# A layer of attention and quantized FFN on eight cores: where constants are set, how first rows, a Wv slab and residual rows are loaded, and where two transposes stand

### Which function is being tuned?

```python
def _L0_attn_ref(x, Wq, Wk, Wv, Wo):
    q, k, v = ...                                  # x @ W, 16 heads of 128
    scores = jnp.einsum('bthd,bshd->bhts', q, k)
    scores = scores * jnp.tril(jnp.ones((T, T)))   # masked scores are 0, not -inf
    attn = jax.nn.softmax(scores / T ** 0.5, axis=-1)
    out = jnp.einsum('bhts,bshd->bthd', attn, v).reshape(B, T, H * Dh)
    return out @ Wo

def _L0_ffn_ref(x, w13, w2, norm_w):
    xq = _quant_input(x)                           # a row over its largest value, rounded to 127 steps
    x1, x3 = jnp.split(jnp.einsum('bsd,fd->bsf', xq, w13), 2, axis=-1)
    gated = jnp.square(jax.nn.relu(x1)) * x3
    inner = _rmsnorm(gated, norm_w, NORM_EPS)
    return jnp.einsum('bsh,dh->bsd', _quant_input(inner), w2)

x = x + _L0_attn_ref(_layernorm(x), Wq, Wk, Wv, Wo)
x = x + _L0_ffn_ref(_layernorm(x), w13, w2, norm_w)
```

### Which lines change?

The constants are set by VectorE in place of GpSimd, and ScalarE does a first square root of a constant. Block 0 of x comes in four column pieces and the first Wv slab in four pieces, with a semaphore each; identity, masks and norm weights are asked for later, and the second wqk slab after the eighth projection tile. The S tile of each group moves into the first head of that group. Residual rows are loaded as whole 1 MB blocks into the buffers of the sum itself, in place of 256 KB pieces into two small buffers. The transposes of the last two row blocks of the second norm stand inside the first two tiles of FFN1.

```diff
-PRE[NB - 1].append(("S", 0, 0))
 ...
+        if _h % 4 == 0:
+            m.insert(1, ("S", _h // 4, 0))
 ...
-            if _h % 4 == 2:
-                m.append(("S", g + 1, 0))
 ...
     def sync_program(sy):
-        sy.dma_start(xin[0][:], xt_d[0:128, :]).then_inc(d_x[0], 16)
-        sy.dma_start(identf[:], id_d[:]).then_inc(d_const, 16)
-        sy.dma_start(masks[:], mask_d[:]).then_inc(d_const, 16)
-        sy.dma_start(nw[:], nw_d[:]).then_inc(d_const, 16)
+        for e in range(4):
+            sy.dma_start(xin[0][:, e * 512:e * 512 + 512], xt_d[0:128, e * 512:e * 512 + 512]
+                         ).then_inc(d_x0[e], 16)
         for b in range(1, NB):
             if b >= 3:
                 sy.wait_ge(a_xh, b - 2)
+            if b == 4:
+                sy.dma_start(identf[:], id_d[:]).then_inc(d_const, 16)
+                sy.dma_start(masks[:], mask_d[:]).then_inc(d_const, 16)
+                sy.dma_start(nw[:], nw_d[:]).then_inc(d_const, 16)
             sy.dma_start(xin[b % 3][:], xt_d[b * 128:(b + 1) * 128, :]).then_inc(d_x[b % 3], 16)
 
-        for n in range(NQB * 4):
-            tc, e = divmod(n, 4)
-            if n >= 2:
-                sy.wait_ge(v_wo, n - 1)
-            sy.dma_start(xres[n % 2][:], xt_d[tc * 128:(tc + 1) * 128, e * 512:(e + 1) * 512]
-                         ).then_inc(d_xres[n % 2], 16)
-            if e == 1 and tc >= 1:
-                sy.wait_ge(v_wo, 4 * tc)
-                sy.dma_start(x1sp_d[(tc - 1) * 128:tc * 128, :], x1s[(tc - 1) % 3][:]
-                             ).then_inc(d_sp[(tc - 1) % 3], 16)
 ...
+        sy.wait_ge(p_pj, max(last_index("K", H - 1), last_index("Q", H - 1)) + 1)
+        for tc in range(2):
+            sy.dma_start(x1s[tc][:], xt_d[tc * 128:(tc + 1) * 128, :]).then_inc(d_xr[tc], 16)
+        sy.wait_ge(p_s, H * NS)
+        sy.dma_start(x1s[2][:], xt_d[256:384, :]).then_inc(d_xr[2], 16)
+        for tc in range(NQB):
+            sy.wait_ge(v_wo, 4 * tc + 4)
+            sy.dma_start(x1sp_d[tc * 128:(tc + 1) * 128, :], x1s[tc % 3][:]).then_inc(d_sp[tc % 3], 16)
+            if tc + 3 < NQB:
+                sy.wait_ge(a_y, tc + 1)
+                sy.wait_ge(d_sp[tc % 3], 16 * (tc // 3 + 1))
+                sy.dma_start(x1s[tc % 3][:], xt_d[(tc + 3) * 128:(tc + 4) * 128, :]
+                             ).then_inc(d_xr[tc % 3], 16)
 ...
     def gpsimd_program(g):
         g.dma_start(identb[:], id_d[:]).then_inc(d_constb, 16)
-        g.dma_start(wv[:], wv_d[0]).then_inc(d_wv, 16)
+        for q in range(4):
+            g.dma_start(wv[:, q * 2048:(q + 1) * 2048],
+                        wv_d[0][:, q * 2048:(q + 1) * 2048]).then_inc(d_wv0[q], 16)
         g.dma_start(wqk[0][:], wqk_d[0]).then_inc(d_wqk[0], 16)
+        g.wait_ge(p_pj, 8)
         g.dma_start(wqk[1][:], wqk_d[1]).then_inc(d_wqk[1], 16)
-        g.memset(onesb[:], 1.0)
 ...
-        g.drain()
 ...
-        g.memset(cols[:, 126:128], 0.0).then_inc(g_const, 1)
 ...
             if kind == "V":
-                t.wait_ge(d_wv, 16 * (a + 1))
-                if a == 0:
+                if a > 0:
+                    t.wait_ge(d_wv, 16 * a)
+                else:
                     t.wait_ge(v_ev, 2 * b + 2)
                 for c in range(DC):
+                    if a == 0 and c % 4 == 0:
+                        t.wait_ge(d_wv0[c // 4], 16)
 ...
             elif kind == "S":
-                t.wait_ge(a_pj, n)
+                t.wait_ge(a_pj, last_index("V", a) + 1)
 ...
-            if tc >= 1:
+            if 1 <= tc < NQB - 1:
                 transposes2(tc - 1)
 ...
             if ti < 2:
-                t.wait_ge(v_wo, 4 * NQB)
+                t.wait_ge(v_wo, 4 * NQB - 2 + 2 * ti)
 ...
+                    if ti == 0 and x == 0 and c == 7:
+                        transposes2(NQB - 2)
+                    if ti == 1 and x == 1 and c == 7:
+                        transposes2(NQB - 1)
                 ins.then_inc(p_f, 1)
-            if ti == 0:
-                transposes2(NQB - 1)
 ...
     def scalar_program(s):
 ...
-        s.wait_ge(g_const, 1)
+        s.wait_ge(v_const, 1)
+        s.activation(cols[:, 124:125], epsc[:], AF.Sqrt)
 ...
     def vector_program(v):
-        v.wait_ge(g_const, 1)
-        v.wait_ge(d_const, 48)
-        v.tensor_tensor(nw2[:], nw[:], nw[:], op=MUL)
+        v.memset(epsc[:], EPS)
 ...
+        v.memset(cols[:, 126:128], 0.0).then_inc(v_const, 1)
 ...
-                v.wait_ge(d_xres[n % 2], 16 * (n // 2 + 1))
-                if e == 0 and tc >= 3:
-                    v.wait_ge(a_y, tc - 2)
-                    v.wait_ge(d_sp[tc % 3], 16 * (tc // 3))
-                v.tensor_tensor(x1[:, e * 512:e * 512 + 512], bank(n % 4), xres[n % 2][:],
-                                op=ADD).then_inc(v_wo, 1)
+                v.wait_ge(d_xr[tc % 3], 16 * (tc // 3 + 1))
+                v.tensor_tensor(x1[:, e * 512:e * 512 + 512], bank(n % 4),
+                                x1[:, e * 512:e * 512 + 512], op=ADD).then_inc(v_wo, 1)
```

More of the change, by code:

```diff
@@ L174, in build_program @@
     xq = [place(f"xq{i}", (140 + 4 * i) * KIB, D, BF16) for i in range(2)]
-    xres = [place(f"xres{i}", (202 + 2 * i) * KIB, 512, F32) for i in range(2)]
     arena = place("arena", 36 * KIB, FB * TQ, BF16)
@@ L205, in build_program @@
     d_x = [sem(f"d_x{i}") for i in range(3)]
+    d_wv0 = [sem(f"d_wv0{i}") for i in range(4)]
     d_wv = sem("d_wv")
+    d_x0 = [sem(f"d_x0{i}") for i in range(4)]
     d_wqk = [sem(f"d_wqk{i}") for i in range(2)]
     d_wo = [sem(f"d_wo{i}") for i in range(4)]
-    d_xres = [sem(f"d_xres{i}") for i in range(2)]
+    d_xr = [sem(f"d_xr{i}") for i in range(3)]
     d_sp = [sem(f"d_sp{i}") for i in range(3)]
@@ L214, in build_program @@
     d_out = [sem(f"d_out{i}") for i in range(4)]
-    g_const = sem("g_const")
     g_acc = sem("g_acc")
@@ L228, in build_program @@
     a_sd4 = sem("a_sd4")
+    v_const = sem("v_const")
     v_stat = sem("v_stat")
@@ L278, in sync_program @@
                 sy.wait_ge(a_xh, b - 2)
+            if b == 4:
+                sy.dma_start(identf[:], id_d[:]).then_inc(d_const, 16)
+                sy.dma_start(masks[:], mask_d[:]).then_inc(d_const, 16)
+                sy.dma_start(nw[:], nw_d[:]).then_inc(d_const, 16)
             sy.dma_start(xin[b % 3][:], xt_d[b * 128:(b + 1) * 128, :]).then_inc(d_x[b % 3], 16)
-        for n in range(NQB * 4):
-            tc, e = divmod(n, 4)
-            if n >= 2:
-                sy.wait_ge(v_wo, n - 1)
-            sy.dma_start(xres[n % 2][:], xt_d[tc * 128:(tc + 1) * 128, e * 512:(e + 1) * 512]
-                         ).then_inc(d_xres[n % 2], 16)
-            if e == 1 and tc >= 1:
-                sy.wait_ge(v_wo, 4 * tc)
-                sy.dma_start(x1sp_d[(tc - 1) * 128:tc * 128, :], x1s[(tc - 1) % 3][:]
-                             ).then_inc(d_sp[(tc - 1) % 3], 16)
-        sy.wait_ge(v_wo, 4 * NQB)
-        sy.dma_start(x1sp_d[(NQB - 1) * 128:NQB * 128, :], x1s[(NQB - 1) % 3][:]
-                     ).then_inc(d_sp[(NQB - 1) % 3], 16)
+        sy.wait_ge(p_pj, max(last_index("K", H - 1), last_index("Q", H - 1)) + 1)
[11 more added lines that the diff above has]
+                             ).then_inc(d_xr[tc % 3], 16)
         for i in range(3):
@@ L326, in gpsimd_program @@
         g.dma_start(identb[:], id_d[:]).then_inc(d_constb, 16)
-        g.dma_start(wv[:], wv_d[0]).then_inc(d_wv, 16)
+        for q in range(4):
+            g.dma_start(wv[:, q * 2048:(q + 1) * 2048],
+                        wv_d[0][:, q * 2048:(q + 1) * 2048]).then_inc(d_wv0[q], 16)
         g.dma_start(wqk[0][:], wqk_d[0]).then_inc(d_wqk[0], 16)
+        g.wait_ge(p_pj, 8)
         g.dma_start(wqk[1][:], wqk_d[1]).then_inc(d_wqk[1], 16)
-        g.memset(onesb[:], 1.0)
-        g.memset(onesf[:], 1.0)
-        g.memset(epsc[:], EPS)
-        g.memset(ind[:], 0.0)
-        g.drain()
[L335 to L339, removed]
-        g.memset(cols[:, 126:128], 0.0).then_inc(g_const, 1)
         g.wait_ge(p_pj, last_index("V", 0) + 1)
@@ L466, in tensor_program @@
         t.wait_ge(d_constb, 16)
-        t.wait_ge(g_const, 1)
+        t.wait_ge(v_const, 1)
         transposes1(0)
@@ L491, in tensor_program @@
                     if h % 4 == 0:
-                        t.wait_ge(a_pj, INDEX[("S", h // 4, 0)] + 1)
+                        t.wait_ge(a_pj, last_index("V", h // 4) + 1)
                 t.wait_ge(a_exp, K)
@@ L715, in vector_program @@
         lnx3 = lnx[:].rearrange("p (c w) -> p c w", w=T)
-        v.wait_ge(g_const, 1)
-        v.wait_ge(d_const, 48)
-        v.tensor_tensor(nw2[:], nw[:], nw[:], op=MUL)
+        v.memset(epsc[:], EPS)
+        v.memset(onesb[:], 1.0)
+        v.memset(onesf[:], 1.0)
+        v.memset(ind[:], 0.0)
+        v.drain()
+        for i in range(1, NQB):
+            v.memset(ind[:, i * 8:i * 8 + i], 1.0)
+        for j in range(NQB):
+            v.memset(cnt[:, j:j + 1], 128.0 * (NB - 2 - 2 * j))
+        v.drain()
```

(10 more changed lines are left out.)

### What did one profiled run look like?

The page is one execution under the profiler, slowest core; times in us unless marked ns, Lnnn a source line. Parts: engine busy times, 40 slices in busy tenths (PEclk is TensorE's granted clock), DMA queues, the critical chain, the costliest instruction groups (busy, mean ns, idle before and its releaser), DMA issues.

```text
span 1957.1 us, 24676 instructions; the slowest of 8 cores (1953.8 to 1957.1 us)
## 1 busy us (share of the span) xinstructions
PE 1825.4 (93%) x8901; PEld 847.5 (43%) x9076; DVE 679.7 (35%) x1073; ACT 422.7 (22%) x595; POOL 155.5 (8%) x197
## 2 busy tenths in 40 slices
PE   0899999999999999978999999999999997899999
PEld 0454444444444444434444444444444442244444
DVE  0750223222322233446742222222222257921001
ACT  0543333333333334313321111111111110000000
POOL 0000000000000000000012222222222210000000
PEclk9999999999999999998999999999999998999999
DMA  7535004210321044084445454575555408568512
GB/s 155 172 120 86 12 11 65 44 22 1 65 44 22 1 76 76 1 132 147 156 88 86 72 85 68 84 122 88 74 78 76 75 22 140 96 117 157 117 47 65
DMA packets 30068, 154.95 MB, mean 79 GB/s; under 512 B 3584, under 2 KB 3840, under 8 KB 16128
## 3 DMA queue, kind: packets, MB, share of 16 engines
q0 software_dynamic: 12240, 102.80, 34.3%
q1 hardware_dynamic: 17712, 50.56, 8.5%
HBM read 239.36 MB, written 16.78 MB: 131 GB/s over the span
## 4 chain that ended last, share of the span: by engine, by line
PE 84%; DVE 5%; issue 4%; DVEq 3%; ACT 3%; DMA 1%; POOL 0%; ACTq 0%; POOLq 0%; SPq 0%
PE PS L582 30%; PE PS L425 17%; PE PS L611 12%; PE PS L414 9%; PE PS L545 4%; PE PS L509 3%; PE PS L513 3%; DVEq L918 3%; DVE arena L919 2%; PE PS L496 2%; PE PS L494 2%; ACT xhat L654 1%; PE PS L462 1%; DMA xres<-xt 1%; ACT eb L671 0%
## 5 line engine op out<-in xcount | busy, mean ns | idle before, releaser
L582 PE MATMUL PS<-xqfm,slab 128*128 128x512 bf16 x2759 | 608.2, 381 | 4.1 <-DVE sbc L906 0.9
L582 PEld LDWEIGHTS PS<-xqfm,slab 128*128 128x128 bf16 x2816 | 275.7, 98 | 335.9 <-issue 6.0
L425 PE MATMUL PS<-lnx,wqk 128*128 128x512 bf16 x1500 | 354.8, 384 | 1.7
L611 PE MATMUL PS<-w2s,arena 128*128 128x512 bf16 x1380 | 318.3, 384 | 17.8 <-DVE arena L919 7.8
L414 PE MATMUL PS<-wv_sb,lnx 128*128 128x512 bf16 x998 | 230.4, 380 | 1.5
L671 ACT ACTIVATE eb<-PS 128x1024 bf16<-128x1024 f32 (+1 forms) x192 | 155.5, 810 | 338.1 <-DVE PS L784 226.9
L784 DVE TENSOR_TENSOR PS<-PS,masks_sb 128x256 f32<-128x256 f32 x128 | 55.4, 433 | 495.6 <-PE PS L496 495.6
L425 PEld LDWEIGHTS PS<-lnx,wqk 128*128 128x128 bf16 x1536 | 151.0, 99 | 175.3 <-issue 8.1
L611 PEld LDWEIGHTS PS<-w2s,arena 128*128 128x128 bf16 x1408 | 134.9, 98 | 201.1 <-issue 53.6
L859 DVE TENSOR_TENSOR ut<-PS,rt 128x512 f32<-128x512 f32 x88 | 60.8, 691 | 423.5 <-PE PS L582 423.5
L700 ACT ACTIVATE rt<-PS 128x512 f32<-128x512 f32 x88 | 52.5, 597 | 511.4 <-PE PS L582 511.4
(11 more groups left out here) (100 smaller groups left out, 911.1 us busy)
## 6 DMA issues: line engine op xcount, KB each, us to landing
slab<-w POOLq DMA_DIRECT2D x44, 1024.0 KB, 10.9
w2s<-w POOLq DMA_DIRECT2D x16, 1408.0 KB, 14.2
xin<-xt SPq DMA_DIRECT2D x16, 1024.0 KB, 6.5
wqk<-wqk POOLq DMA_DIRECT2D x16, 1024.0 KB, 11.3
wv_sb<-wv POOLq DMA_DIRECT2D x4, 2048.0 KB, 18.2
xres<-xt SPq DMA_DIRECT2D x32, 256.0 KB, 3.1
wo<-wo POOLq DMA_DIRECT2D x4, 2048.0 KB, 16.7
x1sp<-x1s SPq DMA_DIRECT2D x8, 1024.0 KB, 5.2
```

The source lines that it names most:

```text
L425: ins = t.matmul(bank(pb), wqk[a % 2][:, w0 + c * 128:w0 + c * 128 + 128], lnx[:, c * T + b * 512:c * T + b * 512 + 512], start=(c == 0), ...
L582: ins = t.matmul(bank(b0 + x), slab[fb % 4][:, x * D + c * 128:x * D + c * 128 + 128], xqfm[:, c * TQ + hf * 512:c * TQ + hf * 512 + 512], ...
L611: ins = t.matmul(bank(4 * (p % 2) + j), arena[:, f * TQ + hf * 512 + j * 128:f * TQ + hf * 512 + j * 128 + 128], w2s[pc % NW2][:, (f % 11) ...
```

### What were the times without the change?

| what | before |
|---|---|
| timed runs | 1960.36 and 2229.95 us |
| the profiled execution's own time | 1958.68 us |
| its span in the trace, slowest core | 1957.1 us |
| TensorE matmul busy | 1825.4 us (93%) |
| VectorE busy | 679.7 us (35%) |
| ScalarE busy | 422.7 us (22%) |
| GpSimd busy | 155.5 us (8%) |
| bytes moved | 154.95 MB, mean 79 GB/s |

### What did the forecast say?

The prediction took TensorE, busy 93% of the span, as the bound, with its idle time to win: 32 + 11.6 + 3.8 = 47 us off 1960, plus 2 to 3 us for heads, giving 1910 us, range 1898 to 1924.

### Faster or slower?

The kernel now needs 2.4% less time.

The kernel after the change takes 1914.1 us against 1960.5 us before: a ratio of 0.9763, with a 95% interval of 0.9752 to 0.9775, or 46 us less. (Some executions run longer with a lower clock on one die; all times are medians of the others.) The profiled execution took 1914.19 us, its span is 1912.6 us.

What follows compares the result with a forecast made beforehand.

Steps and rivals of the forecast that it cites:

- The drain on GpSimd held the start: Start of the kernel: every other engine waits for GpSimd's constants behind a 38.17 us drain; first V projection only at 58.03 us.
- The start gives 32 us: First stage: with constants off the drain, the first V projection begins at 26 us instead of 58, giving 32 us.
- most of the lead should hold: First stage: later rows of x land in 6.5 us each, two or three in flight, keeping most of the 32 us.
- its milder failure: First stage: rows of x pace it and leave 15 to 20 us of the 32.
- Residual rows, 8 us: Output projection: early residual blocks remove the 4.7 us wait on x1s and the first half of 6.9 us of transposes.
- The danger that was named: Residual blocks: each reload exposed behind the store of an equal block, 65 us more, 1975 us; chance of slower 0.02.
- Suffix sums, 3.8 us: Heads: suffix sums moved into the group's first head no longer wait for the evacuation just before them, saving 3.8 us.
- Better filled heads, 2 to 3 us: Heads: better filled gaps bring 2 to 3 us more, an estimate.
- Last transposes, 3.7 us: Second norm's last transposes, inside FFN1: matmuls ahead hide the last row's VectorE and ScalarE work, saving 3.7 us.

### Why was the prediction right, and where its terms were off?

The forecast was 1910 us, and 1914.1 was measured against 1960.5 before; the direction, the place (TensorE's idle time) and nearly the size came out. Term by term:

- **The drain on GpSimd held the start.** Right in kind. Every engine waited for constants that stood behind a 38 us drain. But with the constants alone moved to VectorE, the kernel took 1948.4 us: 12 us of 46. The transfers that were in flight during the drain then kept the second block of x from VectorE until 37 us.
- **The start gives 32 us, and "most of the lead should hold".** This is the term that was mis-sized: the first stage ended only 18.7 us earlier. The first V projection did begin 28 us earlier, at 29.7 us where 26 was said, but not for the reason given: the last piece of the Wv slab, estimated at 24 us, came only at 33.6, and what TensorE had waited for was the second block of x. Then the lead shrank. The forecast took 6.5 us for a block of x, a median over mostly quiet rows, although the two blocks that were in flight beside weight slabs in the kernel before had taken 30.8 and 38.9 us, their queue included, and landed 8.6 us apart. After the change a block took 10.2 us in the median, and the load of the fifth was 15 us of the chain; TensorE waited 2.5 and 4.0 us for the fourth and fifth and ran at a lower clock behind it. With 13 of the 16 blocks nearly left unloaded, the way from the first V to the first K projection was back at 19 to 21 us over the eight cores, against 24 to 28 after the change and 18 to 19 before. The prediction named this as its milder failure, rows of x that leave 15 to 20 us of the 32, and it is what happened.
- **Which load mattered.** The prediction did not price the loads apart. Undone one at a time, the later second wqk slab is worth 6.1 us and the three small loads moved behind the first blocks of x 4.1 us; cutting loads into pieces is worth nothing (without it the kernel took 1912.3 us).
- **Residual rows, 8 us.** Right in mechanism, too small: with the 256 KB pieces put back the kernel took 12.7 us more. The two waits came to 10.1 us, and the granted clock was 0.73 around the second, which the waits of the profile do not show. The danger that was named, reloads exposed behind the stores for 65 us more, did not come: after the change VectorE's waits list none on these loads.
- **Suffix sums, 3.8 us.** Also too small: put back, they cost 8.3 us. The granted clock fell to 0.79 for 8 us after a tile of 56 narrow matmuls that stood in one stretch behind a wait; cut up between wide matmuls, it stays at 1.00.
- **Better filled heads, 2 to 3 us, an estimate.** Nothing is left for this term. The heads took 711.5 us before and 701.2 after, and with the suffix sums alone put back 710.9.
- **Last transposes, 3.7 us.** FFN1 took 4.6 us less from its first matmul to FFN2's, although 1.06 us of transposes moved into it. That agrees, but it was read from the traces only.

So two terms that were too small by some 9 us together (12.7 against 8, and 8.3 against 3.8) stood against one too large by 13 and one of 2 to 3 us that did not show. The causes were right, but that the sum came out this near is partly luck.

The main cause of the 46 us is TensorE's idle time taken away in three places. The first stage gives 18.7 us: 11.2 with the constants off GpSimd's drain, the rest with loads asked for in the order in which they are needed. The heads give 10.3 us, from the stops around the suffix sums and the low clock behind them. The output projection gives 11.1 us, from the late residual pieces and the low clock behind them. Effects of parts undone one at a time need not add up, so these shares are approximate.

### What carries over to other kernels?

Keep constants and drains off an engine that has just asked for large transfers; but when a wait of tens of microseconds at the start goes, ask what the same transfers will hold up next, and take the time of a load from a stretch where as much else is in flight. Order the first loads by who needs them first: here three small loads, 0.2 MB together, ahead of a block of x cost 4 us, and a slab asked for over 100 us before it was needed cost 6, while loads cut into pieces won nothing. Price a wait of TensorE with the lower clock behind it: here 10.1 us of listed waits cost 12.7 us, and about 5 us cost 8.3.

### What did the runs show of the hardware?

- The drain on GpSimd ended when GpSimd's own loads had landed: the later of the two wqk slabs asked for before it, at 3.3 us, took 38.9 us, and GpSimd's next instruction came at 42.5. A block of x landed at 42.4 us, so this trace alone does not exclude SyncE's loads. But VectorE, which had asked for no loads, was through with the same constants and drains at 2.3 us, with loads of both queues in flight.
- Small loads are slow beside big ones on another queue. The norm weights, 22 KB, took 20.9 to 25.6 us to land where they were asked for at the start, while the weight slabs were coming in. In the kernel before, loads of the two queues landed in pairs, whatever their size: the norm weights took 22.1 us and the 2 MB Wv slab 22.2, two blocks of x 30.8 and 38.9 us and the two wqk slabs the same. The Trainium skill, "DMA: Bandwidth & Descriptors", section "Queues, rings and completion order", says that each DMA engine goes round between queues packet by packet. The runs agree in direction, as the small load came in no sooner than the large one beside it, but they do not show the turns themselves.
- One block of 1 MB, asked for first, was in use at 7.15 us when whole and only at 14.8 us in four column pieces. The Wv slab was whole in the first case and in four pieces in the second, so the cause may lie in either.
- The granted clock of TensorE fell behind short stops when narrow matmuls followed. A wait of 0.8 to 1.3 us and then 56 matmuls of 8 columns were followed by a lower clock for 23 of 32 such tiles over the eight cores; for one of them it was 0.79 over 8 us, and eight wide matmuls took 3.58 us in place of 1.89, as between the levels of 2.4 and 1.2 GHz. Waits of up to 1.4 us without such a tile, one after the other at the end of the heads, left it at 1.00. Why 9 of the 32 tiles did so too is not known.
